# A zeroed scratch tile between the indirect transfers of two expert stages

## The chip, the core and the metric

The kernel runs on one core of one Trainium2 chip. The metric is the device time of one execution in microseconds (us). A core has a matrix engine (TensorE, PE in the profile), three engines for elementwise work (VectorE or DVE, ScalarE or ACT, GpSimd or POOL) and a queue engine (SyncE or SP); data move between the core's memory and DRAM by DMA. Each engine works through its own instructions in order, and engines wait for each other through semaphores. GpSimd also issues the indirect transfers, the ones whose row addresses are computed at run time.

## The reference

The input is 8 sequences of 512 tokens with 128 features. Four layers follow, each with a layer norm ahead and a residual add behind:

```python
x = x + attn_a(layernorm(x))        # linear attention, 16 heads
x = x + ffn(layernorm(x))           # one shared expert and 8 routed ones, 2 per token
x = x + attn_b(layernorm(x))        # causal attention with logarithms, 16 heads
x = x + ffn(layernorm(x))           # the same weights as the first ffn

def ffn(xt):
    shared = silu(xt @ sg.T) * (xt @ su.T) @ sd.T
    p, idx = top_k(sigmoid(xt @ router.T + bias), 2)
    w = scatter(idx, p / p.sum(-1))                     # (tokens, 8)
    y = down_e(silu(gate_e(xt)) * up_e(xt))             # for each expert e
    return shared + sum_e w[:, e] * y[:, e]
```

The reference computes every expert for every token; the kernel computes only the two that a token has chosen.

## The kernel before

The program is one list of instructions per engine, written out by hand: first attention A, then the expert stage `f1` (an object of the class `Experts`), the second attention (`log_attn`), and the expert stage `f2`. The order of each list is the order of the Python calls, with no scheduler behind it.

An expert stage treats the 8 batches in two groups: 3 and 5 batches in `f1`, 6 and 2 in `f2`. For a group it goes as follows.

- VectorE works out for each token and each of its two choices a row number in a sorted order, by expert, in which each expert's rows begin at a multiple of 128. The last step writes `rows_of` (L1170).
- GpSimd **sends** the normalised rows there: `send_tiles` issues one indirect transfer (L950) for each tile of 128 tokens and each choice, from `x_rows` to the DRAM array `x_sorted`. A group of 3 batches has 3 x 4 tiles x 2 choices = 24 sends.
- SyncE waits until all sends of the group have landed, and loads `x_sorted` back by "quads" of 4 x 128 rows (L1027), up to four quads ahead.
- TensorE turns a quad (`quad_turn`, L743) and computes gate and up, turn and down for pairs of 128 rows (L758, L771, L781), each with the weights of the rows' expert; ScalarE and VectorE apply silu and the product (L863, L1204). The work of the shared expert (L724, L735) stands at fixed places among the pairs. ScalarE stores the result to `y_sorted`.
- GpSimd waits until the group's last quad is stored and **fetches** each token's two result rows: `fetch_tile` (L960), 8 transfers for a batch. VectorE then adds them with their gates to the residual (`add_routed`, L1220). In `f1` the first three batches are fetched inside `pool` of the stage, and their adds stand in VectorE's list behind pairs 22, 25 and 27; the other five batches are fetched by `late_fetch`, one transfer after each step of the second attention. In `f2` the adds of batches 1 to 3 stand behind pairs 33, 36 and 38, and those of the others at the end.

So GpSimd has six uninterrupted runs of indirect transfers, which the text calls by letters:

| run | stage | transfers | what waits for its end |
|---|---|---|---|
| A | `f1`, first group | 24 sends | SyncE's load of quad 0, TensorE |
| B | `f1`, second group | 40 sends | SyncE's load of the first quad of that group |
| C | `f1`, batches 1 to 3 | 24 fetches | VectorE's adds, behind which pairs stand |
| D | `f2`, first group | 48 sends, the first nine among masks | SyncE's load of quad 0 |
| E | `f2`, second group | 16 sends | SyncE's load of that group's first quad |
| F | `f2`, batches 1 to 8 | 64 fetches | VectorE's adds, the output |

In run D the first sends are issued by `lead_pool`, three after a step of the second attention. GpSimd's other work in that attention is `mask` (L1781, an affine select over 128x512 or 128x1024 elements), between VectorE or ScalarE ahead of it and TensorE behind it. The small operations L186, L940 and L1789 are reciprocal roots for the layer norms, and `set_values` (L1009) zeroes an array for the second attention.

Of the kernel before, what the change touches and what calls it, by code (L numbers as in the profile page):

```python
# [21 lines left out]
B, T, D = 8, 512, 128  # L22
# [64 lines left out]
def build(nc, x_in, ins, out):  # L87

    ctx = ExitStack()
    with ctx:  # L90
        def sb(name, shape, dtype=F32):
            return ctx.enter_context(nc.sbuf_tensor(name, shape, dtype))

        def sem(name):
            return ctx.enter_context(nc.semaphore(name))
# [393 lines left out]
        VECTOR_LEAD = {0: -12, 5: -3, 6: -6, 8: -5, 9: -2, 10: -4}  # L489
        TENSOR_LEAD = {3: -8, 5: -7, 7: -6, 9: -5}  # L490

        class NothingFollows:
            takes_rest = False

# [16 lines left out]
        class Experts:  # L511
# [430 lines left out]
            def send_tiles(self, p, g, first, last):  # L942

                if first == 0:
                    p.wait_ge(self.chain, self.chain_at(g, LINKS))
                    p.wait_ge(x_zeroed, 16 * 2)
                gt, at = self.tiles(g), g * self.tiles(0)
                for k in range(first, min(last, 2 * gt)):
                    n, t = divmod(k, gt)
                    nc.gpsimd.indirect_dma_start(  # L950
                        out=x_sorted[g][0:self.slots[g] * 128, :], out_offset=bass.IndirectOffsetOnAxis(ap=rows_of[:, n, at + t:at + t + 1], axis=0),
                        in_=x_rows[:, (at + t) // TT, t % TT, :], in_offset=None).then_inc(self.sent, 16)

            def send(self, p, g):
                self.send_tiles(p, g, 0, 2 * self.tiles(g))
# [19 lines left out]
            def fetch(self, p, b):  # L975

                self.wait_fetch(p, b)
                for n in range(2):
                    for t in range(TT):
                        self.fetch_tile(p, b, n, t)  # L980

            def late_fetch(self, p, k):

                b, k = self.first_late + k // (2 * TT), k % (2 * TT)
                if b > B:
                    return
                if k == 0:
                    self.wait_fetch(p, b)
                self.fetch_tile(p, b, k // TT, k % TT)
# [1003 lines left out]
```

## Time and profile before

| | |
|---|---|
| time, median of 3 runs | 1291.97 us (1290.96 to 1297.03) |
| the profiled execution's own time | 1290.59 us |
| its span, first to last instruction | 1288.8 us |
| mean granted TensorE clock, as a share of full speed | 0.86 |
| busy: PE, DVE, ACT, POOL | 933.0, 656.5, 606.5, 458.0 us |
| indirect transfers on POOL | 128 sends, 128 fetches |
| software DMA queue (the indirect transfers) | 16.79 MB, 4.5% of 16 engines' span |

The profile is of one execution. The span leaves 1.8 us of the execution's time outside. An engine's busy time does not tell whether it is late: that stands in the waits, which the source and timeline views give in brackets as the idle time ahead of an instruction and what ended it ("issue" where the profile shows no cause). Line numbers are those of the kernel before.

### The profile page before, as it was taken

To read this page: it belongs to the slowest core of one execution; us is meant where nothing else is said; L and a number is where in the kernel's file an instruction comes from. 1 tells how busy PE (TensorE), PEld (TensorE's weight loads), DVE (VectorE), ACT (ScalarE), POOL (GpSimd) and SP (SyncE) were. 2 spreads that over 40 slices of the span, in tenths; PEclk is the share of its full clock that TensorE was granted. 3 is DMA by queue.
4 is the path that set the end of the run, shared out by engine and by line. 5 is a ranking of instruction groups with operands and counts; after the bars stand their busy time and mean duration, and the time that the engine had idled before them with its cause. 6 is when DMAs were issued, how large, how long until landed. Compare 5 with 4: busy or idle time off the path is not lost.

```text
span 1288.8 us, 19740 instructions
## 1 busy us (share of the span) xinstructions
PE 933.0 (72%) x6976; PEld 550.4 (43%) x6976; DVE 656.5 (51%) x1314; ACT 606.5 (47%) x876; POOL 458.0 (36%) x527
## 2 busy tenths in 40 slices
PE   4776488857996567878787878787766718899930
PEld 3565356645663223323343433333433506667620
DVE  5778333421332446777778778686446303422232
ACT  1231064223454465868677778675532204445410
POOL 1111710470701534645433323343113750130576
PEclk8878589988996877989899999898677859999975
DMA  9600120112424443434343434321100120122242
GB/s 299 185 1 3 58 61 18 35 60 86 115 81 158 152 151 133 158 126 163 126 151 122 144 126 160 114 91 50 48 3 12 47 82 17 56 90 83 79 108 78
DMA packets 110557, 123.29 MB, mean 96 GB/s; under 512 B 9472, under 2 KB 72832, under 8 KB 110336
## 3 DMA queue, kind: packets, MB, share of 16 engines
q1 hardware_dynamic: 81664, 95.01, 22.5%
q0 software_dynamic: 8192, 16.79, 4.5%
q10 hardware_dynamic: 20608, 10.23, 2.7%
q8 instruction: 61, 1.00, 0.3%
q14 instruction: 32, 0.26, 0.1%
HBM read 60.52 MB, written 61.47 MB: 95 GB/s over the span
## 4 chain that ended last, share of the span: by engine, by line
PE 36%; DVE 15%; POOL 13%; DMA 13%; issue 13%; SPq 5%; ACT 4%; POOLq 0%; DVEq 0%; ACTq 0%
DVE ring_b L1675 7%; PE psum L758 6%; POOL r_rows L960 6%; POOL x_sorted L950 6%; DMA stacks<-stack_qr 5%; PE psum L1470 5%; PE psum L1422 4%; PE psum L781 3%; SPq L1820 3%; SPq L1815 3%; DMA stacks<-stack_ky 2%; DMA stack_q<-parts 2%; PE psum L771 2%; PE psum L724 2%; PE psum L1487 2%
## 5 line engine op out<-in xcount | busy, mean ns | idle before, releaser
L1675 DVE TENSOR_SCALAR ring_b<-psum 128x1024 int32<-128x1024 int32 x160 | 195.5, 1222 | 129.1 <-PE psum L1422 128.8
L1549 ACT ACTIVATE ring_a<-psum 128x1024 f32<-128x1024 f32 x160 | 163.3, 1025 | 140.3 <-PE psum L1422 138.6
L1422 PE MATMUL psum<-stacks 32*128 32x128 f32 (+3 forms) x1024 | 105.9, 395 | 133.7 <-DVE ring_b L1675 95.2
L1555 ACT ACTIVATE ring_b<-ring_b 128x1024 f32<-128x1024 f32 x160 | 168.5, 1054 | 44.4 <-DVE ring_b L1675 44.4
L1781 POOL TENSOR_SCALAR_AFFINE_SELECT ring_b<-ring_b 128x512 f32<-128x512 f32 (+1 forms) x112 | 81.7, 742 | 281.7 <-ACT ring_b L1555 281.6
L950 POOL DMA_INDIRECT x_sorted<-r_rows,rows_of x128 | 124.3, 971 | 157.6 <-DVE rows_of L1170 120.3
L960 POOL DMA_INDIRECT r_rows<-y_sorted,rows_of x128 | 128.3, 1002 | 121.5 <-DMA y_sorted<-y_out 89.1
L758 PE MATMUL psum<-w_expert,ring_a 128*128 x312 | 157.7, 629 | 5.6 <-issue 2.7
L1422 PEld LDWEIGHTS psum<-stacks 32*128 32x128 f32 x1024 | 62.1, 198 | 225.9 <-issue 90.0
L1204 DVE TENSOR_TENSOR ring_b<-psum,ring_b 128x512 f32<-128x512 f32 x80 | 53.9, 676 | 175.3 <-ACT ring_b L863 173.2
L1667 DVE TENSOR_SCALAR ring_a<-ring_a 128x1024 f32<-128x1024 f32 x160 | 122.8, 771 | 35.8 <-ACT ring_a L1549 35.8
L1470 PE MATMUL psum<-ring_b,values 128*32 128x256 f32 (+3 forms) x1024 | 112.0, 514 | 0.0
L1781 POOL TENSOR_SCALAR_AFFINE_SELECT ring_a<-ring_a 128x512 f32<-128x512 f32 (+1 forms) x112 | 83.6, 759 | 75.6 <-DVE ring_a L1667 75.6
L1470 PE MATMUL psum<-ring_b,ones_s 128*32 128x256 f32 (+3 forms) x1024 | 109.3, 503 | 0.0
L863 ACT ACTIVATE ring_b<-psum 128x512 f32<-128x512 f32 x80 | 46.9, 586 | 124.2 <-PE psum L758 124.2
L1454 PE MATMUL psum<-ring_a,ones_s 128*32 128x256 f32 (+3 forms) x1024 | 92.5, 471 | 3.5 <-POOL ring_a L1781 2.7
L781 PE MATMUL psum<-w_expert,ring_b 128*128 x624 | 86.9, 284 | 2.8 <-ACT y_out L885 1.7
L781 PEld LDWEIGHTS psum<-w_expert,ring_b 128*128 128x128 f32 x624 | 79.7, 200 | 3.7 <-issue 3.7
L758 PEld LDWEIGHTS psum<-w_expert,ring_a 128*128 128x128 f32 x312 | 56.5, 202 | 49.4 <-issue 49.2
L743 PE MATMUL psum<-identity,ring_a 128*128 128x128 f32 x156 | 26.9, 300 | 57.0 <-issue 38.8
L878 ACT COPY ring_a<-psum 128x512 f32<-128x512 f32 (+1 forms) x40 | 23.0, 574 | 91.3 <-PE psum L743 91.3
L1220 DVE SCALAR_TENSOR_TENSOR x_res<-r_rows,gate,x_res 128x128 f32<-128x128 f32 x128 | 36.6, 347 | 55.9 <-DMA r_rows<-y_sorted,rows_of 55.4
(175 smaller groups left out, 1290.4 us busy)
## 6 DMA issues: line engine op xcount, KB each, us to landing
ring_a<-x_sorted SPq DMA_DIRECT2D x36, 256.0 KB, 3.5
y_sorted<-y_out ACTq DMA_DIRECT2D x36, 256.0 KB, 3.6
stack_q<-parts SPq DMA_DIRECT2D x32, 256.0 KB
stack_ky<-parts SPq DMA_DIRECT2D x32, 256.0 KB
stacks<-stack_q SPq DMA_DIRECT2D x32, 256.0 KB
stacks<-stack_ky SPq DMA_DIRECT2D x32, 256.0 KB
stack_k<-parts SPq DMA_DIRECT2D x32, 256.0 KB
stacks<-stack_k SPq DMA_DIRECT2D x32, 256.0 KB
```

The lines of the kernel that those rows point to most:

```text
L758: mm = nc.tensor.matmul(bank(2 * (k % 2) + m), x_turned[:, n % 2, (i % 4) * 128:(i % 4 + 1) * 128], w["w_expert"][:, bass.ds(columns[m], 2 ...
L781: mm = nc.tensor.matmul(tiles(bank(4))[:, i % 4, :], hidden_turned[:, j % 2, at:at + 128], w["w_expert"][:, bass.ds(self.columns[j][m] + ( ...
L950: nc.gpsimd.indirect_dma_start(out=x_sorted[g][0:self.slots[g] * 128, :], out_offset=bass.IndirectOffsetOnAxis(ap=rows_of[:, n, at + t:at ...
L960: nc.gpsimd.indirect_dma_start(out=fetched[:, b % 4, n, t, :], out_offset=None, in_=y_sorted[self.group_of(b)][0:self.slots[self.group_of( ...
L1422: mm = nc.tensor.matmul(bank(2 * pair + j % 2)[:, column:column + width], keys[rows, s, kb * 128:(kb + 1) * 128], queries[rows, s, q0:q0 + ...
L1454: mm = nc.tensor.matmul(psum[32 * j:32 * j + 32, 4, q0:q0 + width], ones_s[:, s, :], exps[:, n % RING, j, column:column + width], start=i ...
L1470: mm = nc.tensor.matmul(psum[32 * j:32 * j + 32, into, q0:q0 + width], weight, ring[:, m % RING, j, column:column + width], start=i == 0, ...
L1549: nc.scalar.activation(exps[:, n % RING, 2 * u:2 * u + 2, :], psum[:, first:first + 2, :], ACT.Exp, scale=SCALE).then_inc(self.exp, 1)
L1555: nc.scalar.activation(part, part, ACT.Ln, bias=1.0).then_inc(self.ln, 1)
L1667: nc.vector.tensor_scalar(part, part, CLIP_LO, CLIP_HI, ALU.max, ALU.min).then_inc(self.clip, 1)
L1675: nc.vector.tensor_scalar(ring[:, m % RING, HEADS_B[u][0]:HEADS_B[u][1] + 1, :].bitcast(I32), psum[:, first:first + 2, :].bitcast(I32), 0x ...
L1781: ins = nc.gpsimd.affine_select(out=part, in_=part, pattern=[[0, part.ap[1][1]], [1, 128]], compare_op=ALU.is_ge, fill=0.0, base=0, channe ...
```

## The change

A scratch tile of 128x512 fp32 is added, and a helper that zeroes it on GpSimd and then lets GpSimd wait for that very write. The helper is called after every send, and after the fetches of `f1`'s first three batches and of `f2`'s first six. The late fetches of `f1` and the fetches of `f2`'s last two batches are left as they were.

```diff
+        pause_room, paused, pauses = sb("pause_room", [128, T]), sem("paused"), [0]
+
+        def pause(p):
+
+            pauses[0] += 1
+            nc.gpsimd.memset(pause_room[:], 0.0).then_inc(paused, 1)
+            p.wait_ge(paused, pauses[0])
...
                         in_=x_rows[:, (at + t) // TT, t % TT, :], in_offset=None).then_inc(self.sent, 16)
+                    pause(p)
...
                         self.fetch_tile(p, b, n, t)
+                        if self.following.takes_rest or b < self.first_late:
+                            pause(p)
```

This makes 128 + 24 + 48 = 200 memsets. The lists of the other four engines are unchanged.

GpSimd's list at the end of run A and the beginning of run B, before (sends in L950, the reciprocal roots in L940; in brackets the semaphores that an instruction waits for):

```order
L457 TENSOR_TENSOR w_shared<-w_expert,w_shared 128x256 [waits split_high]
L950 DMA x_sorted<-r_rows,rows_of 3968x128 [waits x_zeroed,f1_chain]
L950 DMA x_sorted<-r_rows,rows_of 3968x128 x23
L940 TENSOR_TENSOR f_rstd<-f_var_eps,neg_half 128x4 [waits f1_var_ready] x5
L950 DMA x_sorted<-r_rows,rows_of 6016x128 [waits x_zeroed,f1_chain]
```

and the same place now (the sends are in L958, the memset in L497, the roots in L948):

```order
L958 DMA x_sorted<-r_rows,rows_of 3968x128 [waits paused]
L497 MEMSET pause_room 128x512
L948 TENSOR_TENSOR f_rstd<-f_var_eps,neg_half 128x4 [waits f1_var_ready,paused]
L948 TENSOR_TENSOR f_rstd<-f_var_eps,neg_half 128x4 [waits f1_var_ready] x4
L958 DMA x_sorted<-r_rows,rows_of 6016x128 [waits x_zeroed,f1_chain]
```

Each send but the first of a run now waits for the memset between it and its predecessor, and the first root behind the run waits for the last memset.

In run D, where masks of the second attention (L1781) stand between the first sends, GpSimd's list before:

```order
L950 DMA x_sorted<-r_rows,rows_of 7040x128 x3
L1781 AFFINE_SELECT ring_b<-ring_b 128x4x128 [waits b_ln]
L1781 AFFINE_SELECT ring_b<-ring_b 128x4x128
L950 DMA x_sorted<-r_rows,rows_of 7040x128 x3
L1781 AFFINE_SELECT ring_b<-ring_b 128x4x128 [waits b_ln]
L950 DMA x_sorted<-r_rows,rows_of 7040x128 x39
```

and now, from the third send of a group of three to the first of the next (masks in L1792):

```order
L958 DMA x_sorted<-r_rows,rows_of 7040x128 [waits paused]
L497 MEMSET pause_room 128x512
L1792 AFFINE_SELECT ring_b<-ring_b 128x4x128 [waits b_ln,paused]
L1792 AFFINE_SELECT ring_b<-ring_b 128x4x128
L958 DMA x_sorted<-r_rows,rows_of 7040x128
```

The masks stand at the same places among the sends as before, each behind one more memset.

The end of GpSimd's list, where run F goes over from batch 6 to batches 7 and 8, before:

```order
L960 DMA r_rows<-y_sorted,rows_of 128x128 [waits f2_x]
L960 DMA r_rows<-y_sorted,rows_of 128x128 x7
L960 DMA r_rows<-y_sorted,rows_of 128x128 [waits y_stored1,f2_x,y_stored0,f2_sent]
L960 DMA r_rows<-y_sorted,rows_of 128x128 x7
L960 DMA r_rows<-y_sorted,rows_of 128x128 [waits f2_x]
```

and now (fetches in L969):

```order
L969 DMA r_rows<-y_sorted,rows_of 128x128 [waits paused]
L497 MEMSET pause_room 128x512
L969 DMA r_rows<-y_sorted,rows_of 128x128 [waits y_stored1,y_stored0,f2_x,f2_sent,paused]
L969 DMA r_rows<-y_sorted,rows_of 128x128 x7
L969 DMA r_rows<-y_sorted,rows_of 128x128 [waits f2_x]
```

A memset stands in front of each of the first 48 fetches' successors, and none among the last 16.

## Rows read from the trace of the kernel before

**Rows 1.** The page's part 4: share of the span by engine, then by line.

```profile
PE 36%; DVE 15%; POOL 13%; DMA 13%; issue 13%; SPq 5%; ACT 4%; POOLq 0%; DVEq 0%; ACTq 0%
DVE ring_b L1675 7%; PE psum L758 6%; POOL r_rows L960 6%; POOL x_sorted L950 6%; DMA stacks<-stack_qr 5%; PE psum L1470 5%; PE psum L1422 4%; PE psum L781 3%; SPq L1820 3%; SPq L1815 3%; DMA stacks<-stack_ky 2%; DMA stack_q<-parts 2%; PE psum L771 2%; PE psum L724 2%; PE psum L1487 2%
```

**Rows 2.** Source view of the sends: durations in ns, min/median/max.

```profile
L950 POOL DMA_INDIRECT x_sorted<-r_rows,rows_of x128: 954/958/1387, 126.2 to 1141.4; - x128
...
DMA to landing us min/median/max: 2.2/2.2/3.3
```

**Rows 3.** Source view of the fetches, same columns.

```profile
L960 POOL DMA_INDIRECT r_rows<-y_sorted,rows_of x128: 940/944/1382, 320.1 to 1281.3; - x128
```

**Rows 4.** GpSimd timeline, ends of runs: start, duration, engine, line, operation, idle before.

```profile
156.26 0.96 POOL L950 DMA_INDIRECT x_sorted<-r_rows,rows_of  x1 [0.30 <-issue]
...
240.88 1.03 POOL L950 DMA_INDIRECT x_sorted<-r_rows,rows_of  x1 [50.92 <-DVE rows_of L1170]
...
290.19 0.96 POOL L950 DMA_INDIRECT x_sorted<-r_rows,rows_of  x1 [0.30 <-issue]
...
349.06 0.94 POOL L960 DMA_INDIRECT r_rows<-y_sorted,rows_of  x1 [0.30 <-issue]
...
1202.47 1.00 POOL L960 DMA_INDIRECT r_rows<-y_sorted,rows_of  x1 [60.07 <-DMA y_sorted<-y_out]
```

**Rows 5.** TensorE timeline: the first turn of rows behind the sends.

```profile
161.45 1.09 PE L743 MATMUL psum<-identity,ring_a 128*128 128x128 f32 x4 [11.49 <-issue]
...
295.25 1.11 PE L743 MATMUL psum<-identity,ring_a 128*128 128x128 f32 x4 [16.44 <-DMA ring_a<-x_sorted]
...
1058.99 1.09 PE L743 MATMUL psum<-identity,ring_a 128*128 128x128 f32 x4 [27.28 <-issue]
...
1187.25 0.60 PE L743 MATMUL psum<-identity,ring_a 128*128 128x128 f32 x4
```

**Rows 6.** GpSimd timeline, run D: transfers among masks.

```profile
989.45 1.06 POOL L950 DMA_INDIRECT x_sorted<-r_rows,rows_of  x1 [1.82 <-DVE rows_of L1170]
...
993.93 0.63 POOL L1781 TENSOR_SCALAR_AFFINE_SELECT ring_b<-ring_b 128x512 f32<-128x512 f32 x1 [0.89 <-ACT ring_b L1555]
...
999.91 1.22 POOL L1781 TENSOR_SCALAR_AFFINE_SELECT ring_b<-ring_b 128x512 f32<-128x512 f32 x2 [1.69 <-ACT ring_b L1555]
...
1003.83 0.96 POOL L950 DMA_INDIRECT x_sorted<-r_rows,rows_of  x1 [0.30 <-issue]
1004.79 0.65 POOL L1781 TENSOR_SCALAR_AFFINE_SELECT ring_b<-ring_b 128x512 f32<-128x512 f32 x1
1005.62 0.97 POOL L950 DMA_INDIRECT x_sorted<-r_rows,rows_of  x1 [0.17 <-issue]
...
1053.91 0.96 POOL L950 DMA_INDIRECT x_sorted<-r_rows,rows_of  x1 [0.30 <-issue]
```

**Rows 7.** VectorE timeline: the adds of the third batch.

```profile
351.67 2.31 DVE L1220 SCALAR_TENSOR_TENSOR x_res<-r_rows,gate,x_res 128x128 f32<-128x128 f32 x8 [2.17 <-DMA r_rows<-y_sorted,rows_of]
```

**Rows 8.** Groups of GpSimd by line: count, busy us, mean ns.

```profile
L1009 POOL MEMSET values<- 128x4096 f32 x1 | 3.5, 3534 | 0.0
...
L442 POOL MEMSET x_res<- 128x1024 f32 x1 | 0.9, 942 | 0.0
```

**Rows 9.** VectorE timeline: the place that GpSimd waits for.

```profile
240.41 0.18 DVE L1170 CAST rows_of<-ring_a 128x40 int32<-128x40 f32 x1
```

**Rows 10.** Windows: length, PE, PEld, DVE, ACT, POOL busy (instructions), granted clock, DMA.

```profile
336.20:341.40 5.20, 5.15 (x20) 4.04 (x21) 0.59 (x1) 1.17 (x2) 3.79 (x5) 0.67 0.29 51
344.50:348.00 3.50, 3.50 (x22) 2.49 (x21) 2.22 (x7) 1.66 (x3) 2.59 (x4) 1.00 0.28 70
```

**Rows 11.** GpSimd timeline, attention part: fetches with no transfer close before.

```profile
415.61 1.02 POOL L960 DMA_INDIRECT r_rows<-y_sorted,rows_of  x1 [0.15 <-issue]
...
420.54 0.94 POOL L960 DMA_INDIRECT r_rows<-y_sorted,rows_of  x1 [0.15 <-issue]
```

**Rows 12.** Chain of waits ahead of run F: start, duration, what.

```profile
1201.75 0.73 issue
```

## The prediction

> **What bounds the kernel now.** I read the chain of waits first, then the source views of the two kinds of indirect transfer, then the timelines of GpSimd and of the engines that wait behind it. In the chain the two transfer lines, L950 and L960, hold 6% each [rows 1], although GpSimd is busy for only 36% of the span: these are stretches in which all else waits for GpSimd to issue. A send keeps GpSimd for 0.958 us and lands 2.2 us after its issue [rows 2], a fetch keeps it for 0.944 us [rows 3]. Inside a run nothing stands between them but 0.30 us of "issue", so that sends follow each other every 1.26 us: run B goes from 240.88 to 290.19, 39 steps of 1.264 [rows 4]. Fetches take 1.25 (63 steps from 1202.47 to 1281.3) [rows 3, 4].
>
> Which runs lie on the path? The reader should compare the start of the last send with the start of the first turn on TensorE behind it. In A it is 156.26 to 161.45 = 5.19 us, in B 290.19 to 295.25 = 5.06, in D 1053.91 (a row of the group after) to 1058.99 = 5.08 [rows 4 to 6]. That is the time for one send to land and one quad to be loaded, and it is the same in all three; TensorE had been idle for 11.49, 16.44 and 27.28 us at that point, once with the load named as releaser and twice with nothing named. So three runs of sends are on the path, to the last microsecond. Run E is not: its last send starts at 1141.4 [rows 2], and the turn that needs it is at 1187.25 with no idle time before it [rows 5]; against the 5.1 us of the others that is a reserve of 40.7 us. In C the adds of batch 3 start at 351.67, 2.61 us behind the last fetch at 349.06, with VectorE idle and the fetch named [rows 4, 7]; the attention's statistics and the product that TensorE waits for stand behind these adds in VectorE's list. F is the end of the kernel: its last fetch starts at 1281.3 [rows 3], of a span of 1288.8.
>
> **What a pause costs.** The memset itself: this trace has one over 4096 elements, 3.534 us, and one over 1024, 0.942 us [rows 8], which gives 0.844 ns an element and 0.08 us fixed, so 0.51 us for 512 (an estimate). It begins when the transfer's row ends: in run D a mask that was ready begins at 1004.79, where the send of 1003.83 ends [rows 6]. Then the next send waits for the memset. Where a send waits for a signal from VectorE, it starts 0.29 us after the writer's end (240.41 + 0.18, then 240.88) and takes 1.03 instead of 0.958 [rows 4, 9]. No row shows GpSimd waiting for itself ahead of a transfer, so I bound it. With this start and the usual duration a step is 0.96 + 0.51 + 0.29 = 1.76, 0.50 more than now; with the longer duration 0.57. Low end: send, ready mask and send without any wait take 1.79 (1003.83 to 1005.62) with a mask of 0.65 [rows 6]; with 0.51 for the 0.65 it is 1.65, 0.39 more. High end: a memset as slow as the mask of its size, with the 1.03, is 0.65 + 0.29 + 1.03 - 1.26 = 0.71 more. I take 0.53 per pause, between 0.50 and 0.57 and nearest to the row in which a send does wait.
>
> The Trainium skill (Perfetto Trace Analysis, section GPSIMD Engine Instruction) calls a GpSimd row's own span unreliable and advises the spacing from start to start. The trace agrees where it can be checked (0.958 + 0.30 is the 1.26 of the spacing); spacing alone would give the low end of 0.39, and with that the low case below.
>
> **The sum, run by run.** The pause behind the last transfer of a run delays only what stands behind it on GpSimd, so a run of n transfers grows by n - 1 pauses.
> - A: 23 x 0.53 = 12.2 us. The root (L940) behind the run also starts 0.5 us later still, but its user on VectorE stands ahead of the first pair's product, which comes after TensorE's turn 5 us later: nothing.
> - B: 39 x 0.53 = 20.7.
> - C: 23 x 0.53 = 12.2. Besides, the second and third batches of adds now come 8 x 1.78 = 14.2 us apart, more than the pairs between them take, so TensorE stalls once more and begins cold. After the stall ahead of 336.2 the four steps turn, down, quad turn and gate took 5.2 us at a granted clock of 0.67 (a mean over both levels, 1.2 and 2.4 GHz), against 3.5 us at 1.00, all 2.4 GHz [rows 10]: 1.7 us. Some of this is in the present restart already, so I take 1.0. The zeroing for the attention (L1009) moves by as much as the adds do and stays beside them.
> - D: GpSimd was idle twice among the masks, 0.89 and 1.69 us [rows 6]; these 2.6 us swallow the first pauses. The masks come up to 2 us late and TensorE's work behind them with them, but after that work it waits 27 us for the turn anyway. 47 x 0.53 - 2.6 = 22.3.
> - E: 15 x 0.53 = 8 us, hidden in 40.7.
> - F: the first 48 of 64 fetches have a pause behind them, and all 48 lie ahead of the last fetch: 25.4. TensorE's last pairs wait longer for the adds between them, but that was done well ahead of the end and stays so.
>
> TensorE's restarts behind A, B and D are cold now as well, so nothing is added there. Nothing is removed anywhere, and the late fetches are untouched. Sum: 12.2 + 20.7 + 12.2 + 1.0 + 22.3 + 25.4 = 93.8. On the profiled execution's own 1290.59 us that is 1384.4; the median of the runs shown, 1291.97, lies 1.4 us higher, so I predict 1385.
>
> **The rivals.**
> - *One of the five runs hides its pauses.* C is the likeliest: its adds are spread over three places among the pairs, and TensorE has pairs to do meanwhile. For: VectorE's wait ahead of the third batch is only 2.17 us [rows 7]. Against: that wait is above zero already, and every later fetch makes it longer. Without C the time would be 1385 - 13 = 1372.
> - *The wait for its own memset is slow.* Ahead of run F, 0.73 us of "issue" pass between the last wait and the first fetch [rows 12]. If each pause had that, it would cost 0.51 + 0.73 - 0.30 = 0.94 or, with 0.03 for the slower start, 0.97: 133 x 0.97 + 47 x 0.97 - 2.6 + 1.0 = 173, so 1465. Against: the sends behind VectorE's signal needed 0.29.
> - *The memset lies partly beside the transfer's own time*, because a row on GpSimd does not fill all of the engine. With 0.2 a pause it is 180 x 0.2 - 1.6 = 34, so 1326. Against: the mask in run D lengthened the step by nearly its own time.
> - *Not slower.* The 1.26 us would be the pace at which the transfer queue takes transfers, and GpSimd's 0.958 us mostly a wait for room in it. A memset would then use time that GpSimd now stands still; up to the point at which memset and issue exceed that wait nothing changes, and the time stays at 1292. For: the step is the same in every run, whoever else uses the DMA engines. Against: two fetches in the attention, 4.93 us apart, of which the second took 0.94 us as well [rows 11], with no queue ahead of it. So this is GpSimd's own work.
>
> A rule of the Trainium skill speaks for that last rival. DMA: Bandwidth & Descriptors, section Anatomy of one DMA, gives about 2.0 us fixed per transfer plus its bytes at 436 GB/s, by estimate 2.15 us for the 64 KB here. Were that a pace, a step of 1.78 would be hidden in it. The trace agrees with it as a latency (2.2 us to landing) and not as a pace, since sends follow at 1.26.
>
> **Chances.** Forecast as summed, with a pause between 0.39 and 0.71 (1360 to 1418 by the same sum): 0.72. One run hidden: 0.13. Slow own wait: 0.06. Memset partly beside: 0.07. Not slower: 0.02. The range leaves out the two far rivals and the upper edge of the forecast's own: 1357 to 1412. A measurement of this kernel can tell about 0.5%, 6.5 us, from no change; all cases but the last are slower by more, so slower has 0.98, the same 0.015 and faster 0.005.
>
> **What would show it.** In the changed profile sends should start every 1.79 us with a memset of about 0.51 us between, and fetches likewise except the last 16, which stay at 1.25. The distance from the last send to TensorE's turn should still be 5.1 us in A, B and D, with TensorE idle about 24, 37 and 50 us ahead of it; E's turn should have no idle time ahead of it; run F should last 104 instead of 79 us. A step under 1.6 or over 2.0 us would refute the price, and a distance above 5.1 us would refute that the run is the path.

## The result, and the profile after

The changed kernel takes 1387.32 us (median of 8 runs, 1384.91 to 1389.57); the kernel before took 1293.98 us beside it (1290.96 to 1297.40, 8 runs). The ratio is 1.0721, with a 95% interval from 1.0703 to 1.0738: some 93 us more. The profiled execution took 1385.03 us with a span of 1383.3, 94.4 us more than that of before. One execution of the kernel with pauses in run D alone (below) took 2178.66 us, for which no cause is shown, and that kernel's time is given without it.

The two lines of part 4 of the page, which answer to [rows 1]:

```profile
PE 34%; POOL 19%; DVE 15%; issue 12%; DMA 11%; SPq 5%; ACT 4%; POOLq 0%; DVEq 0%; ACTq 0%
DVE ring_b L1686 6%; POOL pause_room L497 6%; POOL x_sorted L958 6%; POOL r_rows L969 6%; PE psum L766 6%; PE psum L1481 5%; PE psum L1433 4%; DMA stacks<-stack_qr 4%; PE psum L789 3%; SPq L1826 2%; SPq L1831 2%; DMA stacks<-stack_ky 2%; PE psum L1498 2%; PE psum L779 1%; PE psum L732 1%
```

GpSimd's share of the chain rises from 13 to 19%. The new line L497, the memset, holds 6% (6.3 in the chain by line, so some 87 of 1383.3 us), about as much as the sends (now L958) or the fetches (now L969). A change that puts a line into the chain with four fifths of its busy time (107.8 us for all 200) has put most of it into the stretches where everything waits. In order of time these are the pauses of runs B, C, D and F. The chain holds no pause of run A: ahead of TensorE's turn behind A it gives 22.51 us to "issue". That A counts too shows in TensorE's turns, below, and not in the chain.

The three lines in the source views (durations in ns, min/median/max; first and last start in us), against [rows 2, 3]:

```profile
L958 POOL DMA_INDIRECT x_sorted<-r_rows,rows_of x128: 964/967/1359, 127.8 to 1218.4; - x128
...
L969 POOL DMA_INDIRECT r_rows<-y_sorted,rows_of x128: 943/952/1380, 352.9 to 1375.7; - x128
...
L497 POOL MEMSET pause_room<- x200: 538/539/550, 129.1 to 1356.1; 128x512 f32 x100
```

The transfers cost nearly what they did, 0.967 for 0.958 us and 0.952 for 0.944. A memset takes 0.539 us and its length hardly varies. VectorE and ScalarE are busy as long as before (658.0 for 656.5 us, 606.9 for 606.5), so the memsets do not cost by slowing their work. TensorE's busy time is 944.6 us for 933.0, at a mean granted clock of 0.832 for 0.860. The beginning and the last send of run B in the GpSimd timeline (start, duration, engine, line, operation; in brackets the idle time before and what ended it), against [rows 4]:

```profile
253.64 1.03 POOL L958 DMA_INDIRECT x_sorted<-r_rows,rows_of  x1 [50.23 <-DVE rows_of L1181]
254.68 0.54 POOL L497 MEMSET pause_room<- 128x512 f32 x1
255.50 0.96 POOL L958 DMA_INDIRECT x_sorted<-r_rows,rows_of  x1 [0.28 <-POOL pause_room L497]
...
323.29 0.97 POOL L958 DMA_INDIRECT x_sorted<-r_rows,rows_of  x1 [0.28 <-POOL pause_room L497]
```

The memset begins where the transfer ends, and the next send starts 0.28 us behind it, now with the memset named as releaser. 39 steps from 253.64 to 323.29 are 1.786 us each, against 1.264.

Put side by side, the six runs account for the difference (us; length from the first start to the last, and the stretch from the last start of the run before to the first of this one):

| run | length before | after | more | stretch ahead, before | after |
|---|---|---|---|---|---|
| A | 30.09 | 41.98 | 11.89 | 126.17 | 127.77 |
| B | 49.31 | 69.65 | 20.34 | 84.62 | 83.89 |
| C | 28.92 | 40.58 | 11.66 | 29.95 | 29.58 |
| D | 64.46 | 86.68 | 22.22 | 640.39 | 642.08 |
| E | 19.02 | 27.55 | 8.53 | 68.51 | 68.61 |
| F | 78.84 | 104.84 | 26.00 | 61.03 | 52.49 |

Runs A, B, C, D and F are 92.1 us longer. Run E is 8.5 longer and the stretch behind it 8.5 shorter, to a hundredth of a microsecond: it is hidden. What is left, 2.4 us, is the sum of small differences in the other stretches, of both signs.

TensorE's turns of the first rows behind runs A, B, D and E, against [rows 5]:

```profile
174.88 1.09 PE L751 MATMUL psum<-identity,ring_a 128*128 128x128 f32 x4 [22.51 <-issue]
...
328.56 1.12 PE L751 MATMUL psum<-identity,ring_a 128*128 128x128 f32 x4 [35.73 <-DMA ring_a<-x_sorted]
...
1127.46 1.09 PE L751 MATMUL psum<-identity,ring_a 128*128 128x128 f32 x4 [48.31 <-issue]
...
1255.65 0.60 PE L751 MATMUL psum<-identity,ring_a 128*128 128x128 f32 x4
```

The last sends of the four runs start at 169.75, 323.29, 1122.21 and 1218.37. The first three turns follow 5.13, 5.27 and 5.25 us behind (5.19, 5.06 and 5.08 before), with TensorE idle 22.5, 35.7 and 48.3 us ahead of them (11.5, 16.4 and 27.3 before). The fourth follows 37.3 us behind its send and has no idle time ahead of it.

Run D among the masks, against [rows 6]:

```profile
1035.53 1.06 POOL L958 DMA_INDIRECT x_sorted<-r_rows,rows_of  x1 [1.82 <-DVE rows_of L1181]
...
1039.22 1.18 POOL L958 DMA_INDIRECT x_sorted<-r_rows,rows_of  x1 [0.28 <-POOL pause_room L497]
1040.40 0.54 POOL L497 MEMSET pause_room<- 128x512 f32 x1
1041.02 0.63 POOL L1792 TENSOR_SCALAR_AFFINE_SELECT ring_b<-ring_b 128x512 f32<-128x512 f32 x1
1041.81 0.98 POOL L958 DMA_INDIRECT x_sorted<-r_rows,rows_of  x1 [0.16 <-issue]
...
1046.37 0.54 POOL L497 MEMSET pause_room<- 128x512 f32 x1
1046.98 1.22 POOL L1792 TENSOR_SCALAR_AFFINE_SELECT ring_b<-ring_b 128x512 f32<-128x512 f32 x2
1048.36 0.98 POOL L958 DMA_INDIRECT x_sorted<-r_rows,rows_of  x1 [0.16 <-issue]
...
1122.21 0.97 POOL L958 DMA_INDIRECT x_sorted<-r_rows,rows_of  x1 [0.28 <-POOL pause_room L497]
```

The masks at 1041.02 and 1046.98 had been preceded by 0.89 and 1.69 us of idle time; now they begin right behind a memset. That is the time that the first pauses take for nothing.

### The profile page after: what moved, and what is told of

Same layout as the page of the kernel before. It is cut to its first block, busy times and chain, and to the rows that moved or that the text cites. A ratio compares the mean times of both kernels' runs of the same rounds, so it can differ in the third digit from the quotient of the medians.

```text
span 1383.3 us, 19950 instructions
## 1 busy us (share of the span) xinstructions
PE 944.6 (68%) x6976; PEld 556.2 (40%) x6976; DVE 658.0 (48%) x1314; ACT 606.9 (44%) x876; POOL 567.1 (41%) x727
## 4 chain that ended last, share of the span: by engine, by line
PE 34%; POOL 19%; DVE 15%; issue 12%; DMA 11%; SPq 5%; ACT 4%; POOLq 0%; DVEq 0%; ACTq 0%
DVE ring_b L1686 6%; POOL pause_room L497 6%; POOL x_sorted L958 6%; POOL r_rows L969 6%; PE psum L766 6%; PE psum L1481 5%; PE psum L1433 4%; DMA stacks<-stack_qr 4%; PE psum L789 3%; SPq L1826 2%; SPq L1831 2%; DMA stacks<-stack_ky 2%; PE psum L1498 2%; PE psum L779 1%; PE psum L732 1%
## 5 line engine op out<-in xcount | busy, mean ns | idle before, releaser
L1792 POOL TENSOR_SCALAR_AFFINE_SELECT ring_b<-ring_b 128x512 f32<-128x512 f32 (+1 forms) x112 | 81.7, 743 | 281.5 <-ACT ring_b L1566 281.3
L958 POOL DMA_INDIRECT x_sorted<-r_rows,rows_of x128 | 125.2, 978 | 154.4 <-DVE rows_of L1181 119.6
L969 POOL DMA_INDIRECT r_rows<-y_sorted,rows_of x128 | 128.5, 1004 | 110.2 <-DMA y_sorted<-y_out 79.1
L1792 POOL TENSOR_SCALAR_AFFINE_SELECT ring_a<-ring_a 128x512 f32<-128x512 f32 (+1 forms) x112 | 83.8, 762 | 76.5 <-DVE ring_a L1678 76.5
L497 POOL MEMSET pause_room<- 128x512 f32 x200 | 107.8, 539 | 0.2
```

The source lines that it names most:

```text
L497: nc.gpsimd.memset(pause_room[:], 0.0).then_inc(paused, 1)
L958: nc.gpsimd.indirect_dma_start(out=x_sorted[g][0:self.slots[g] * 128, :], out_offset=bass.IndirectOffsetOnAxis(ap=rows_of[:, n, at + t:at ...
L969: nc.gpsimd.indirect_dma_start(out=fetched[:, b % 4, n, t, :], out_offset=None, in_=y_sorted[self.group_of(b)][0:self.slots[self.group_of( ...
L1792: ins = nc.gpsimd.affine_select(out=part, in_=part, pattern=[[0, part.ap[1][1]], [1, 128]], compare_op=ALU.is_ge, fill=0.0, base=0, channe ...
```

## The experiments

All were run beside the kernel before. It took 1294.59 us in the median (17 runs) beside the two kernels with one column, the one with 496 columns and the one with pauses in run C alone, and 1293.88 us (23 runs) beside the others. Diffs are against the changed kernel.

**The memset as small as can be, with its wait.**

```diff
-            nc.gpsimd.memset(pause_room[:], 0.0).then_inc(paused, 1)
+            nc.gpsimd.memset(pause_room[:, 0:1], 0.0).then_inc(paused, 1)
```

> The memset covers one column instead of 512; every wait stays. Theory (the price of a pause is the memset's own length in GpSimd's serial list, and the wait for it only replaces the 0.30 us of issue that stand between two transfers anyway): a step between sends of 0.965 + 0.10 + 0.28 = 1.35 us instead of 1.26 before and 1.78 in the changed kernel, so 0.09 a pause; over the runs A, B, C, D and F 133 x 0.09 + 47 x 0.09 - 1.6 = about 14 us above the kernel before (+1.1%). Rival (GpSimd's wait for its own instruction is what costs, whatever the memset's size): the step stays near 1.78 and the time within 20 us of the changed kernel's +94 us.

Measured: 1312.56 us, ratio 1.0156 [1.0127, 1.0184], so 16 to 24 us more. Three rows of run B:

```profile
249.94 0.96 POOL L958 DMA_INDIRECT x_sorted<-r_rows,rows_of  x1 [0.28 <-POOL pause_room L497]
250.90 0.11 POOL L497 MEMSET pause_room<- 128x1 f32 x1
251.29 0.96 POOL L958 DMA_INDIRECT x_sorted<-r_rows,rows_of  x1 [0.28 <-POOL pause_room L497]
```

The step is 1.35 us, as expected, and the wait is once more 0.28. Of the 94 us nearly four fifths are gone with the size of the memset alone, so the rival (the wait is what costs) falls. The total is some 2 us above the expected 14 at the least. In the profile the five runs on the path are longer by 16.2 us, 1.3 of it in one stall in run F that is told of below, and the attention between C and D by 5.3, of which the section on the hardware says why it proves nothing.

**The memset as small, and no wait.**

```diff
-        pause_room, paused, pauses = sb("pause_room", [128, T]), sem("paused"), [0]
+        pause_room, paused, pauses = sb("pause_room", [128, 256]), sem("paused"), [0]
...
-            nc.gpsimd.memset(pause_room[:], 0.0).then_inc(paused, 1)
-            p.wait_ge(paused, pauses[0])
+            nc.gpsimd.memset(pause_room[:, pauses[0]:pauses[0] + 1], 0.0).then_inc(paused, 1)
```

> The memset covers one column, each time another one of a tile of 256, and GpSimd does not wait for it. In the trace of before a transfer behind a mask started after 0.15 to 0.17 us, and one behind another transfer after 0.30. Theory (the 0.30 us belong to two transfers in direct succession, and any instruction between them takes that away): a step of 0.965 + 0.10 + 0.16 = 1.22 us, 0.04 less than before, and the time about 7 us below the kernel before (-0.5%); with the memset's row partly beside its neighbours up to 0.10 less a step and -18 us. Rival (a transfer needs its 0.30 us of preparation from the end of the last one, and the shorter gap behind a mask is that preparation done beside the mask): the step stays at 1.26 us or grows by the 0.10 of the memset, and the time lies 0 to 18 us above before.

Measured: 1295.03 us, ratio 1.0007 [0.9990, 1.0023]: no difference. Run B:

```profile
250.11 0.96 POOL L957 DMA_INDIRECT x_sorted<-r_rows,rows_of  x1 [0.19 <-issue]
251.06 0.12 POOL L497 MEMSET pause_room<- 128x1 f32 x1
251.38 0.96 POOL L957 DMA_INDIRECT x_sorted<-r_rows,rows_of  x1 [0.19 <-issue]
```

My theory of this experiment, a step of 1.22 us, is wrong, and the rival is right: the step is 1.264, that of the kernel before to a nanosecond (39 steps from 238.68 to 287.98). 0.12 us of memset and 0.19 of issue fill the 0.30 that had stood between two transfers. So these 0.30 us run on beside a memset of one column, and such an instruction without a wait is free in them. How much longer work they would hide this run does not tell; the next one bears on it. Here the Trainium skill's advice (Perfetto Trace Analysis, section GPSIMD Engine Instruction: go by the spacing of starts, not by the length of a row) is what decides: the memset's row has a length, and the spacing shows that it costs nothing.

**Nearly the whole memset, and a wait only for an older one.**

```diff
-        pause_room, paused, pauses = sb("pause_room", [128, T]), sem("paused"), [0]
+        pause_room, paused, pauses = sb("pause_room", [128, 2, 496]), sem("paused"), [0]
...
-            nc.gpsimd.memset(pause_room[:], 0.0).then_inc(paused, 1)
-            p.wait_ge(paused, pauses[0])
+            if pauses[0] > 2:
+                p.wait_ge(paused, pauses[0] - 2)
+            nc.gpsimd.memset(pause_room[:, pauses[0] % 2, :], 0.0).then_inc(paused, 1)
```

> The memset covers 496 columns of one half of a tile, in turn; GpSimd waits ahead of a memset for the last but one, which has long ended, and no transfer waits for a memset. Theory: what the wait adds over no wait is the difference of the gaps, 0.28 against 0.16 us, so the step is 0.965 + 0.53 + 0.16 = 1.65 us, 0.39 a pause, and the time 133 x 0.39 + 47 x 0.39 - 2.6 + 1.7 = 69 us above before (+5.4%), against +94 us for the changed kernel. Rival (without the wait the memset runs beside the transfer's row, since only the wait made it end first): a step under 1.45 us and less than +40 us.

Measured: 1365.14 us, ratio 1.0552 [1.0522, 1.0583], 68 to 75 us more; expected 69. Run B:

```profile
250.32 0.96 POOL L959 DMA_INDIRECT x_sorted<-r_rows,rows_of  x1 [0.17 <-issue]
251.27 0.54 POOL L499 MEMSET pause_room<- 128x496 f32 x1
251.97 0.96 POOL L959 DMA_INDIRECT x_sorted<-r_rows,rows_of  x1 [0.17 <-issue]
```

The step is 1.658 us, and the transfer starts 0.17 us behind the memset instead of 0.28. So the wait is worth 0.11 us a pause, and the memset without it 0.39, three quarters of the price. Some 0.13 us of the memset's 0.526 cost nothing, about as much as the 0.12 of the memset of one column. The rival, a memset beside the transfer's own time, falls: without any wait between them the starts of the transfers are still 0.39 us further apart than before.

**The memset nearly twice as large.**

```diff
-        pause_room, paused, pauses = sb("pause_room", [128, T]), sem("paused"), [0]
+        pause_room, paused, pauses = sb("pause_room", [128, 992]), sem("paused"), [0]
```

> The memset covers 992 columns instead of 512, with all its waits. Theory (a pause costs the memset's length plus 0.28 of wait less the 0.30 of issue): the memset takes about 0.92 us, a step 0.965 + 0.92 + 0.28 = 2.16 us, 0.90 a pause; 133 x 0.90 + 47 x 0.90 - 2.6 + 1.7 = 161 us above before (+12.5%); run E's 14 us more stay hidden. Rival (a pause has a price of its own that does not depend on the memset's size, and TensorE's other work takes part of it up): less than +130 us.

Measured: 1459.91 us, ratio 1.1269 [1.1222, 1.1315], 158 to 170 us more; expected 161. Three rows of run B:

```profile
262.27 0.96 POOL L958 DMA_INDIRECT x_sorted<-r_rows,rows_of  x1 [0.28 <-POOL pause_room L497]
263.24 0.94 POOL L497 MEMSET pause_room<- 128x992 f32 x1
264.45 0.97 POOL L958 DMA_INDIRECT x_sorted<-r_rows,rows_of  x1 [0.28 <-POOL pause_room L497]
```

0.938 us of memset, 0.28 of wait, a step of 2.18. The price of a pause follows the memset's length, from 0.09 us at one column over 0.52 at 512 to 0.92 at 992, and the total follows the price. Run E is 33.50 us long here, 14.5 more than before, and still hidden: the stretch behind it falls from 61.03 to 46.56.

**Pauses in run C alone.**

```diff
-                    pause(p)
...
-                        if self.following.takes_rest or b < self.first_late:
+                        if self.following.takes_rest:
                             pause(p)
```

> Only the 24 fetches of run C have a pause behind them; the sends and run F have none. Theory (run C is on the path with all of it): 23 x 0.51 = 11.7 us, and 1.7 us for one colder restart of TensorE, so about 13 us above before (+1.0%), with VectorE's wait ahead of the third batch of adds at 10 to 11 us instead of 2.2. Rival (TensorE's other pairs and the attention's slack take it up): 0 to 4 us above before.

Measured: 1307.41 us, ratio 1.0109 [1.0088, 1.0129], 11 to 17 us more; expected 13. VectorE's three batches of adds in the timeline:

```profile
335.65 2.31 DVE L1230 SCALAR_TENSOR_TENSOR x_res<-r_rows,gate,x_res 128x128 f32<-128x128 f32 x8 [6.64 <-DMA r_rows<-y_sorted,rows_of]
...
349.80 2.31 DVE L1230 SCALAR_TENSOR_TENSOR x_res<-r_rows,gate,x_res 128x128 f32<-128x128 f32 x8 [3.31 <-DMA r_rows<-y_sorted,rows_of]
...
364.00 2.31 DVE L1230 SCALAR_TENSOR_TENSOR x_res<-r_rows,gate,x_res 128x128 f32<-128x128 f32 x8 [10.68 <-DMA r_rows<-y_sorted,rows_of]
```

The idle time ahead of the third batch is 10.68 us, against 2.17 in [rows 7]; the run lasts 40.69 us, 11.8 more. So run C hides nothing, and the first rival of the prediction falls.

**Pauses in run D alone.**

```diff
                         in_=x_rows[:, (at + t) // TT, t % TT, :], in_offset=None).then_inc(self.sent, 16)
-                    pause(p)
+                    if self.led and g == 0:
+                        pause(p)
...
-                        if self.following.takes_rest or b < self.first_late:
-                            pause(p)
```

> Only the 48 sends of run D have a pause behind them. Theory (run D is on the path, with the idle time among the masks taken off): 47 x 0.52 - 2.6 = 22 us above before (+1.7%); in the trace run D lasts 86 to 87 us instead of 64.5, TensorE's first turn stands 5.1 us behind the last send as before, and the third step of the run (with a mask in it) is no longer than the others by more than the mask. Rival (the masks, 1 to 2 us later, hold up the second attention and so the start of the stage): more than 26 us.

Measured: 1317.96 us (median of five), ratio 1.0163 [1.0122, 1.0205], 16 to 27 us more; expected 22. The last send (GpSimd) and TensorE's turn behind it:

```profile
1081.14 0.97 POOL L958 DMA_INDIRECT x_sorted<-r_rows,rows_of  x1 [0.28 <-POOL pause_room L497]
```

```profile
1086.31 1.09 PE L751 MATMUL psum<-identity,ring_a 128*128 128x128 f32 x4 [48.26 <-issue]
```

5.17 us lie between them, with TensorE idle for 48.26. Run D lasts 86.73 us, 22.3 more than before: 47 pauses of 0.52 would be 24.4, less some 2.2 of the 2.6 us of idle time among the masks. The interval of the times alone could not have told these two apart; the trace does. The masks do not hold the stage up, since TensorE's turn still follows the last send by the 5.1 to 5.2 us of before.

**Pauses in run E alone.**

```diff
-                    pause(p)
+                    if self.led and g == 1:
+                        pause(p)
...
-                        if self.following.takes_rest or b < self.first_late:
-                            pause(p)
```

> Only the 16 sends of run E have a pause behind them. Theory (run E has a reserve of 40.7 us before TensorE needs its rows): run E grows by 15 x 0.52 = 8 us, TensorE's first turn of that group still has no idle time ahead of it, and the time is that of before (0 to 1 us). Rival (GpSimd's list is the path throughout, or its memsets slow the neighbours down): 8 us above before (+0.6%).

Measured: 1292.86 us, ratio 0.9988 [0.9966, 1.0010]: no difference. The last send of the run and, on TensorE, the first turn of the group:

```profile
1153.98 0.96 POOL L958 DMA_INDIRECT x_sorted<-r_rows,rows_of  x1 [0.28 <-POOL pause_room L497]
```

```profile
1191.30 0.60 PE L751 MATMUL psum<-identity,ring_a 128*128 128x128 f32 x4
```

The run is 8.5 us longer, and its last send still starts 37 us before the turn that needs it, where the sends on the path start 5. GpSimd's list as such is not the path; its runs are, where something waits behind them.

**The tile without the memsets.**

```diff
-                    pause(p)
...
-                        if self.following.takes_rest or b < self.first_late:
-                            pause(p)
```

> The scratch tile and its semaphore are there, and nothing uses them; the tiles declared behind it lie 2 KB further on. Theory: no difference from before (0 us), so that nothing of the 94 us comes from the tile's place. Rival (in the profile of the changed kernel the first transfer of run A starts 1.6 us later than before, ahead of any pause: the other places of the tiles cost that): 1 to 3 us above before, with the first send at 127 to 128 us again.

Measured: 1294.24 us, ratio 0.9993 [0.9972, 1.0013]: no difference. The first send:

```profile
127.01 1.36 POOL L958 DMA_INDIRECT x_sorted<-r_rows,rows_of  x1 [14.61 <-DVE rows_of L1178]
```

It does start at 127.01, in the range that the rival named. But run A starts at 126.0 and 124.8 in the two kernels above that pause only in E and only in D and have the tile at the same place, so this start scatters by 3 us from one profile to another, and the tile is not what moves it.

## Why the prediction was right

**The place.** The step that carried the prediction was the choice of the runs on the path, by the 5.1 us between the last send and TensorE's turn. It held in all three runs of sends. By the prediction's words a distance above 5.1 us would have refuted it, and two of the three became 5.27 and 5.25, 0.2 us more than before. That bound was set too tight, for A had 5.19 us before the change; 0.2 us beside 20 do not touch the mechanism. The experiments with C, D and E alone confirm it from three sides: two runs pass their pauses on in full, apart from D's idle time, and one passes on nothing. A, B and F were not tried alone; for them the rows and the sum speak. That the profile named "issue" ahead of two of the three turns did not matter, since the interval was the same as where it named the load.

**The price.** A pause was put at 0.53 us and costs 0.52 between sends and 0.51 between fetches. The parts were off in directions that cancel: the memset takes 0.539 us instead of the estimated 0.51, the start behind it 0.28 instead of 0.29, and the transfer behind a wait 0.967, not the 1.03 of a first send. So that the term came out within 0.01 us is in part luck. The low end of the range, 0.39 without a wait, was measured by itself: it is 0.39, where a transfer does not wait for the memset. One agreement that the prediction names is none: 0.958 + 0.30 gives the spacing of 1.26 by construction, since the 0.30 is the spacing less the duration. What does test a row's length is the memset's: 992 columns instead of 512 make the row 0.40 us longer and the step as well, while the 0.12 us of the one column without a wait leave the step as it was.

**The sum.**

| term | predicted, us | measured, us |
|---|---|---|
| A | 12.2 | 11.9 |
| B | 20.7 | 20.3 |
| C | 12.2 | 11.7 |
| C, TensorE's cold restart | 1.0 | 0.6 |
| D | 22.3 | 22.2 |
| E | 0 | 0 |
| F | 25.4 | 26.0 |
| all | 93.8 | 94.4 in the profile, 91 to 95.5 by the ratio |

The measured terms add up to 92.7; the other 1.7 us lie in small differences elsewhere, as in the table of the stretches. For the restart, TensorE's timeline behind C's adds (first two turns of a pair), before and after:

```profile
356.04 0.66 PE L771 MATMUL psum<-identity,ring_b 128*128 128x128 f32 x4 [1.26 <-DVE ring_b L1204]
...
359.88 0.60 PE L771 MATMUL psum<-identity,ring_b 128*128 128x128 f32 x4
```

```profile
400.34 1.11 PE L779 MATMUL psum<-identity,ring_b 128*128 128x128 f32 x4 [8.02 <-DVE ring_b L1215]
...
404.77 0.60 PE L779 MATMUL psum<-identity,ring_b 128*128 128x128 f32 x4
```

The two are 4.43 us apart at a granted clock of 0.68, a mean of both levels; the same two were 3.84 us apart before, at 1.00, that is 2.4 GHz. The adds ahead of it came as foreseen, against [rows 7]:

```profile
367.74 2.31 DVE L1231 SCALAR_TENSOR_TENSOR x_res<-r_rows,gate,x_res 128x128 f32<-128x128 f32 x8 [6.54 <-DMA r_rows<-y_sorted,rows_of]
...
381.87 2.31 DVE L1231 SCALAR_TENSOR_TENSOR x_res<-r_rows,gate,x_res 128x128 f32<-128x128 f32 x8 [3.62 <-DMA r_rows<-y_sorted,rows_of]
...
395.97 2.31 DVE L1231 SCALAR_TENSOR_TENSOR x_res<-r_rows,gate,x_res 128x128 f32<-128x128 f32 x8 [10.59 <-DMA r_rows<-y_sorted,rows_of]
```

14.1 us lie between one batch and the next, 8 steps of 1.764. VectorE waits 6.54, 3.62 and 10.59 us, and TensorE's extra stall comes at the third.

**The rivals.** One run hidden: no. A slow wait for the own memset: no, 0.28 us. The memset beside the transfer's own time: no; some 0.13 us of it pass in the 0.30 between two transfers, and only where no transfer waits for it. Not slower: no; a pace of the queue would have hidden the memset, and the step grew by 0.52 of its 0.54 us and followed its size.

## What to carry to other kernels

An engine that is busy for 36% of the span can still set the time: look for stretches where one engine issues and another waits, and compare the distance from the last issue to the first use over several such stretches. If it is the same everywhere and the waiting engine is idle ahead of it, they are likely on the path, whatever the profile names as releaser; here run D with its pauses alone bore that out. In such a stretch an instruction put between two others is paid for as often as it stands there, and its price is read from the spacing of starts: here a short write without a wait was free, and one of half a microsecond cost three quarters of itself without a wait and nearly all of itself with one.

## What had not been expected of the hardware

The 0.30 us between two indirect transfers is not a price of direct succession. It passes beside other work of GpSimd: 0.12 us of memset fit into it for nothing, and a step of 1.264 us stayed one.

One step in run F was longer by 1.27 us with nothing named. GpSimd's timeline of the changed kernel:

```profile
1270.86 0.99 POOL L969 DMA_INDIRECT r_rows<-y_sorted,rows_of  x1 [50.98 <-DMA y_sorted<-y_out]
...
1313.28 0.95 POOL L969 DMA_INDIRECT r_rows<-y_sorted,rows_of  x1 [0.27 <-POOL pause_room L497]
1314.23 0.54 POOL L497 MEMSET pause_room<- 128x512 f32 x1
1316.31 0.95 POOL L969 DMA_INDIRECT r_rows<-y_sorted,rows_of  x1 [1.54 <-issue]
...
1358.19 0.95 POOL L969 DMA_INDIRECT r_rows<-y_sorted,rows_of  x1 [0.30 <-issue]
...
1375.70 0.95 POOL L969 DMA_INDIRECT r_rows<-y_sorted,rows_of  x1 [0.30 <-issue]
```

The 26th fetch starts 1.54 us behind a memset and not 0.27; the last 16 are again 1.25 us apart. The same step, the 25th of the run, is longer by 1.26 us in the kernel with one column and by 1.27 in that with 992 columns, all three of 19,950 instructions, and in none of the other kernels, of which two have ten instructions fewer. So it seems to go with a place in the program. What causes it no run here shows, and it stays open. These 1.3 us are what F came out above 24.7 (48 pauses of 0.515).

Run E has a like step, at its second send:

```profile
1193.39 0.97 POOL L958 DMA_INDIRECT x_sorted<-r_rows,rows_of  x1 [0.98 <-POOL pause_room L497]
```

The send starts 0.98 us behind the memset and not 0.28. The same step has 0.98 in the kernel with pauses in E alone, in the one with one column and a wait and in the one with 992 columns, and does not in the two whose transfers do not wait for the memset. That is why run E grew by 8.5 us and not by 15 x 0.52 = 7.8; it is hidden with the rest of E, and its cause stays open too.

The stretch between the last start of C and the first of D, most of it the second attention, in which the kernels do not differ, took from 640.2 to 647.0 us in the ten profiles. So the 1.7 us by which that stretch was longer in the changed kernel, and the 5.3 us in the kernel with one column, are no effect of theirs that these runs could show, and terms of a microsecond are to be read from the rows and not from totals.
